# A fused decoder block: VectorE's waits on itself at the reader, score maxima as a step of their own, 20 filler products instead of 65, and the orders of all engines found anew

### What does this kernel compute?

```python
# B = 16 batches, T = 128 tokens, C = 128 channels, all float32
x = x + attn(layernorm(x))          # token-mixing with a recurrence over time
#   key, value = k_in @ wk.T, v_in @ wv.T; receptance = sigmoid(r_in @ wr.T)
#   (each input mixes a token with the one before it)
#   step: mo = max(mx, k + first); out = (e1*num + e2*v) / (e1*den + e2)
#         ms = max(mx + w, k); num, den = e1s*num + e2s*v, e1s*den + e2s
#   attn = (receptance * wkv) @ wo.T
x = x + xattn(layernorm(x), ctx)    # 16 heads of 8, 77 context rows of 96
#   softmax(q @ k.T * 8**-0.5) @ v, then @ Wo
x = x + ffn(layernorm(x))           # 8 experts, all of them computed, 128 -> 512 -> 128
#   gates = entmax15(xt @ Wr + br)  # over the 8 experts
#   out = sum_e gates[:, e] * (relu(xt @ W1[e] + b1[e]) @ W2[e] + b2[e])
```

### What does the change do?

A result of DVE that DVE itself reads is now waited for at the reader: `done` notes the count that an instruction brings, and `after` waits for it. Before, `link` waited right behind the instruction. Only some links are changed so; those inside `support`, `gates`, `weigh` and `stats` stay. The maximum over a tile of scores, first half of the step `scores`, is now a step `peak` with a place of its own in DVE's table. `WARM` goes from 65 to 20. The table of places of every engine is another one; the kinds of steps and their arithmetic are the same.

```diff
-ATTENTION_PARTS = ("scores", "turn_probs", "probs_v")
-WARM = 65
+ATTENTION_PARTS = ("scores", "peak", "turn_probs", "probs_v")
+WARM = 20
...
     "tensor": {
-        "warm": (0, 4, 5, 8, 11, 12, 13, 14, 15, 19, 20, 21, 22, 23, 28, 29, 30, 33, 34, 36, 37, 39, 40, 42, 43, 44,
-            46, 47, 48, 49, 50, 51, 52, 55, 56, 58, 60, 62, 63, 65, 66, 68, 69, 72, 75, 78, 79, 90, 92, 93, 97, 105,
-            107, 108, 111, 113, 115, 117, 118, 119, 124, 125, 126, 132, 135),
-        "turn0": (1, 7, 16, 41, 54, 59, 133, 435),
...
+        "turn0": (0, 5, 10, 18, 23, 39, 86, 388),
...
+        "warm": (4, 12, 20, 24, 25, 26, 27, 30, 31, 32, 33, 34, 40, 42, 43, 48, 60, 61, 78, 82),
...
-        "turn2": (114, 116, 208, 210, 272, 300, 357, 367, 423, 472, 517, 532, 615, 643, 658, 665),
+        "turn2": (76, 77, 162, 163, 233, 254, 312, 325, 375, 432, 470, 485, 571, 603, 613, 621),
...
     "vector": {
-        "turn2": (102, 103, 157, 158, 184, 201, 227, 233, 265, 300, 328, 337, 368, 376, 381, 386),
+        "turn2": (109, 111, 172, 173, 210, 226, 259, 268, 305, 347, 376, 387, 430, 440, 445, 450),
...
@@ DVE @@
+            made = {}
+            def done(st, ins):
+                chain[0] += 1
+                ins.then_inc(dve_step, 1)
+                made[st] = chain[0]
+            def after(st):
+                dve.wait_ge(dve_step, made[st])
@@ stats @@
                 if k == 0:
                     dve.wait_ge(x_in[g], 16)
+                elif k == 1:
+                    wait_moved(dve, ("mixed", g))
+                else:
+                    wait_moved(dve, ("attended", g, b))
@@ maximum; exponent, i == 0 and i == 2 @@
-                dve.wait_ge(maximum_ready, g + 1)
+                    dve.wait_ge(maximum_ready, g + 1)
@@ weighted, then its readers @@
-                link(v.tensor_tensor(now(ev[:, 0:n]), now(ex[:, 1, 0:n]), now(v_sb[:, 0:n]), ALU.mult))
+                done(st, v.tensor_tensor(now(ev[:, 0:n]), now(ex[:, 1, 0:n]), now(v_sb[:, 0:n]), ALU.mult))
...
+                after(("weighted", st[1]))
...
@@ mixed, attended @@
-                wait_moved(dve, st)
@@ scores @@
-            def scores(st):
+            def peak(st):
                 u = NQ * START[st[1]] + st[2]
                 dve.wait_ge(scores_full, u + 1)
                 s = bank_s[u % 2][:, 0:SQ].rearrange("p (h m) -> p h m", m=M)
-                link(v.tensor_reduce(smax[:, u % 2, :], s, AX_X, ALU.max))
+                done(st, v.tensor_reduce(smax[:, u % 2, :], s, AX_X, ALU.max))
+            def scores(st):
+                u = NQ * START[st[1]] + st[2]
+                s = bank_s[u % 2][:, 0:SQ].rearrange("p (h m) -> p h m", m=M)
+                after(("peak", st[1], st[2]))
```

More of the change, by code:

```diff
@@ L120 @@
     "sync": {
[L121 to L127, removed]
+        "load": (0, 5, 7, 11, 13, 16, 19, 20, 21, 23, 24, 31, 32, 33, 34, 41),
@@ L128 @@
+        "replicate": (1, 2, 3, 6, 9, 10, 25, 35, 39, 49, 54, 58, 59, 64, 65, 75),
+        "keys": (4, 8, 12, 28, 30, 36, 40, 47, 50, 55, 57, 60, 67, 71, 73, 80),
+        "stack": (14, 18, 22, 29, 37, 38, 44, 48, 52, 56, 61, 66, 68, 72, 74, 81),
+        "query": (15, 26, 42, 45, 51, 62, 69, 76),
+        "ask": (17, 27, 43, 46, 53, 63, 70, 79),
+        "store": (77, 78, 82, 83, 84),
     },
     "gpsimd": {
-        "stats0": (0, 1, 2, 3, 6, 7, 16, 28),
-        "exponent": (None, 4, None, None, None, 9, None, None, None, 14, None, None, None, 21, None, None, None, 30,
-            None, None, None, 97, None, None, None, 119, None, None, None, 136, None, None),
@@ L133 @@
[L133 to L137, removed]
[5 rows of a table removed]
+        "stats0": (0, 1, 2, 3, 6, 9, 16, 17),
+        "exponent": (None, 4, None, None, None, 8, None, None, None, 15, None, None, None, 22, None, None, None, 30,
+            None, None, None, 97, None, None, None, 121, None, None, None, 134, None, None),
@@ L143 @@
+        "denominator": (5, 13, 19, 29, 72, 111, 130, 148),
+        "split": (7, 10, 12, 14, 18, 20, 21, 24, 25, 26, 35, 44, 45, 50, 61, 70),
+        "stats1": (11, 23, 47, 69, 96, 127, 145, 157),
+        "stats2": (27, 28, 51, 57, 78, 88, 104, 106, 123, 137, 150, 155, 178, 187, 193, 195),
+        "hidden": (31, 32, 33, 34, 36, 37, 38, 39, 40, 42, 43, 46, 48, 49, 52, 53, 54, 55, 56, 58, 59, 60, 62, 63,
[5 rows of a table added]
             202, 203, 204, 205, 206, 208, 209, 210, 211, 212, 213, 214, 215, 216, 217, 218, 219, 220, 221, 222, 223,
@@ L144 @@
             224, 225, 226, 227, 228),
-        "support": (44, 71, 115, 165, 207),
+        "support": (41, 77, 115, 164, 207),
     },
     "scalar": {
[L148 to L166, removed]
@@ L167 @@
-        "hidden": (76, 77, 79, 80, 85, 86, 87, 90, 97, 99, 102, 110, 118, 119, 126, 131, 132, 133, 135, 141, 142,
[7 rows of a table removed]
-        "down": (91, 92, 93, 94, 104, 105, 106, 107, 127, 128, 129, 130, 136, 137, 138, 139, 145, 146, 147, 148, 157,
[5 rows of a table removed]
+        "turn0": (0, 8, 13, 25, 34, 42, 83, 333),
+        "key": (1, 12, 20, 33, 69, 234, 296, 345),
+        "value": (2, 11, 15, 38, 78, 266, 312, 364),
+        "exp": (3, 4, 5, 6, 18, 19, 24, 27, 30, 31, 35, 36, 61, 62, 64, 71, 79, 80, 123, 124, 255, 264, 265, 268,
+            326, 327, 338, 339, 353, 356, 358, 359),
@@ new lines @@
+        "receptance": (7, 22, 23, 39, 70, 271, 301, 357),
+        "keys": (9, 10, 16, 55, 75, 112, 121, 209, 222, 278, 282, 328, 361, 404, 416, 455),
+        "split": (14, 17, 21, 29, 32, 37, 43, 52, 54, 66, 74, 108, 109, 125, 143, 153),
+        "turn1": (26, 65, 133, 191, 246, 340, 391, 432),
+        "query": (28, 67, 137, 198, 249, 342, 392, 441),
+        "scores": (40, 41, 45, 46, 50, 51, 57, 58, 86, 87, 94, 97, 107, 111, 114, 116, 165, 166, 174, 175, 179, 180,
+            186, 193, 223, 224, 233, 235, 236, 237, 251, 253, 283, 291, 293, 294, 306, 310, 315, 329, 362, 363, 372,
+            374, 383, 384, 390, 394, 414, 415, 429, 438, 442, 443, 459, 460, 467, 469, 474, 480, 494, 495, 496, 497),
@@ new lines @@
+        "turn_probs": (44, 47, 48, 49, 53, 56, 59, 60, 95, 96, 100, 101, 110, 115, 117, 119, 168, 169, 177, 178, 182,
+            183, 195, 196, 229, 230, 243, 244, 247, 250, 254, 261, 285, 295, 298, 299, 313, 320, 324, 331, 369, 373,
+            378, 385, 388, 389, 393, 397, 421, 428, 439, 445, 446, 448, 466, 471, 479, 482, 484, 493, 500, 502, 509,
+            515),
+        "turn_heads": (63, 68, 122, 127, 185, 210, 260, 267, 309, 350, 395, 407, 468, 498, 512, 522),
+        "turn2": (72, 73, 146, 147, 206, 219, 272, 281, 323, 376, 405, 417, 486, 513, 521, 523),
@@ L181 @@
+        "hidden": (76, 77, 81, 82, 84, 85, 88, 89, 98, 99, 106, 113, 118, 120, 126, 132, 134, 135, 136, 142, 144,
[7 rows of a table added]
+        "down": (90, 91, 92, 93, 102, 103, 104, 105, 128, 129, 130, 131, 138, 139, 140, 141, 149, 150, 151, 152, 157,
[5 rows of a table added]
             526, 527, 535, 536, 537, 538, 543, 544, 545, 546, 551, 552, 553, 554, 558, 559, 560, 561, 567, 568, 569,
@@ L184 @@
     "tensor": {
-        "warm": (0, 4, 5, 8, 11, 12, 13, 14, 15, 19, 20, 21, 22, 23, 28, 29, 30, 33, 34, 36, 37, 39, 40, 42, 43, 44,
[3 rows of a table removed]
[L189 to L207, removed]
-        "turn_heads": (101, 106, 180, 184, 258, 282, 342, 351, 407, 446, 501, 524, 591, 626, 642, 659),
-        "attended": (103, 109, 183, 188, 261, 289, 348, 355, 410, 451, 504, 526, 602, 637, 647, 661),
@@ L210 @@
-        "turn2": (114, 116, 208, 210, 272, 300, 357, 367, 423, 472, 517, 532, 615, 643, 658, 665),
-        "router": (121, 213, 374, 540, 671),
-        "hidden": (122, 123, 127, 130, 134, 137, 142, 146, 147, 148, 157, 164, 169, 170, 182, 185, 189, 193, 196,
[7 rows of a table removed]
-        "down": (136, 138, 141, 145, 150, 151, 154, 156, 165, 174, 181, 186, 190, 191, 194, 199, 202, 203, 206, 207,
[7 rows of a table removed]
-        "gated": (187, 192, 197, 212, 219, 253, 274, 279, 292, 319, 337, 360, 379, 392, 402, 416, 425, 438, 450, 475,
-            487, 509, 534, 548, 570, 572, 588, 613, 625, 662, 667, 669, 690, 697, 711, 716, 725, 733, 739, 741),
+        "turn0": (0, 5, 10, 18, 23, 39, 86, 388),
@@ new lines @@
+        "key": (1, 9, 14, 22, 74, 268, 339, 399),
+        "value": (2, 8, 11, 28, 83, 304, 363, 417),
+        "receptance": (3, 16, 17, 29, 75, 311, 348, 411),
+        "warm": (4, 12, 20, 24, 25, 26, 27, 30, 31, 32, 33, 34, 40, 42, 43, 48, 60, 61, 78, 82),
+        "context": (6, 7, 13, 57, 79, 123, 133, 239, 258, 318, 326, 381, 416, 467, 481, 528),
+        "mixed": (15, 38, 116, 161, 248, 373, 431, 479),
+        "turn1": (19, 68, 144, 213, 284, 391, 451, 500),
+        "query": (21, 71, 152, 223, 288, 395, 454, 513),
@@ new lines @@
+        "scores": (35, 36, 37, 41, 46, 47, 54, 55, 88, 92, 94, 95, 101, 113, 114, 119, 178, 180, 185, 187, 193, 194,
+            200, 203, 252, 253, 259, 260, 267, 269, 279, 282, 316, 321, 323, 328, 345, 346, 357, 358, 413, 414, 418,
```

(100 more changed lines are left out.)

### What does the profiler show before the change?

The page is one execution under the profiler, slowest core; times in us unless marked ns, Lnnn a source line. Parts: engine busy times, 40 slices in busy tenths (PEclk is TensorE's granted clock), DMA queues, the critical chain, the costliest instruction groups (busy, mean ns, idle before and its releaser), DMA issues.

```text
span 367.5 us, 7321 instructions
## 1 busy us (share of the span) xinstructions
PE 347.8 (95%) x2130; PEld 302.9 (82%) x2130; DVE 270.5 (74%) x766; ACT 284.0 (77%) x650; POOL 250.6 (68%) x296
## 2 busy tenths in 40 slices
PE   2999999979989989999999999999999999999994
PEld 1788898979889989998788888888888877778873
DVE  7999998998898787699978777887637335937222
ACT  2444465787999889898889996888788984899992
POOL 3667735975887664485877676667576674798882
PEclk9999999999999999999999999999999998999999
DMA  6547463401824232232005222340230000000000
GB/s 203 158 111 189 142 126 107 128 21 56 183 66 73 87 73 52 88 71 62 1 3 121 50 57 69 64 129 0 88 90 0 2 0 2 29 0 2 2 0 30
DMA packets 32938, 25.12 MB, mean 68 GB/s; under 512 B 23073, under 2 KB 27649, under 8 KB 32898
## 3 DMA queue, kind: packets, MB, share of 16 engines
q1 hardware_dynamic: 32898, 24.64, 26.5%
HBM read 18.22 MB, written 6.41 MB: 67 GB/s over the span
## 4 chain that ended last, share of the span: by engine, by line
PE 78%; DVE 10%; DMA 3%; issue 2%; ACT 2%; POOL 2%; SPq 1%; DVEq 0%; ACTq 0%; POOLq 0%
PE bank_z L1296 8%; PE bank_y L1311 7%; PE bank_z L1298 7%; PE bank_z L1297 7%; PE bank_y L1313 7%; PE bank_y L1312 7%; PE bank_y L1258 6%; PE bank_o L1248 6%; PE bank_m L1231 4%; PE bank_m L1324 4%; PE bank_s L1222 3%; PE bank_o L1252 2%; PE bank_m L1175 2%; PE bank_m L1176 2%; DMA k_stack<-k_spill 2%
## 5 line engine op out<-in xcount | busy, mean ns | idle before, releaser
L618 POOL TENSOR_TENSOR hid_lo<-hid,hid_hi 128x512 fp32r<-128x512 f32 (+1 forms) x160 | 170.3, 1075 | 68.4 <-ACT hid L815 66.4
L811 ACT ACTIVATE hid_hi<-bank_z,pk 128x512 fp32r<-128x512 f32 (+1 forms) x160 | 96.9, 605 | 13.7 <-PE bank_z L1298 8.8
L815 ACT ACTIVATE hid<-bank_z,pk 128x512 f32<-128x512 f32 (+1 forms) x160 | 96.7, 604 | 1.3 <-POOL hid_lo L618 1.3
L1296 PE MATMUL bank_z<-x_hi,w_lo 128*128 128x512 f32 (+1 forms) x160 | 62.4, 390 | 1.2 <-ACT hid L815 1.1
L1311 PE MATMUL bank_y<-hid_hi,w_lo 128*128 128x512 f32 (+1 forms) x160 | 62.2, 389 | 0.7 <-POOL hid_lo L618 0.6
L1139 DVE SCALAR_TENSOR_TENSOR resid<-bank_m,gates,resid 128x128 f32<-128x128 f32 x128 | 36.5, 342 | 27.5 <-PE bank_m L1324 26.9
L1313 PE MATMUL bank_y<-hid_lo,w_hi 128*128 128x512 f32 (+1 forms) x160 | 56.1, 351 | 0.0
L1312 PE MATMUL bank_y<-hid_hi,w_hi 128*128 128x512 f32 (+1 forms) x160 | 56.1, 350 | 0.0
L1298 PE MATMUL bank_z<-x_hi,w_hi 128*128 128x512 f32 (+1 forms) x160 | 55.8, 349 | 0.0
L1297 PE MATMUL bank_z<-x_lo,w_hi 128*128 128x512 f32 (+1 forms) x160 | 55.7, 348 | 0.0
L1258 PE MATMUL bank_y<-pk 128*128 128x256 f32 x130 | 33.7, 384 | 6.7 <-DVE w_before L859 6.7
(11 more groups left out here) (125 smaller groups left out, 691.8 us busy)
## 6 DMA issues: line engine op xcount, KB each, us to landing
k_stack<-k_spill SPq DMA_DIRECT2D x16, 308.0 KB, 3.8
w_raw<-w SPq DMA_DIRECT2D x16, 256.0 KB, 3.0
q_stack<-q_spill SPq DMA_DIRECT2D x8, 384.0 KB, 3.4
k_stack<-k_spill SPq DMA_DIRECT2D x16, 154.0 KB, 4.0
q_spill<-q_parts SPq DMA_DIRECT2D x8, 256.0 KB, 2.1
k_spill<-k_parts SPq DMA_DIRECT2D x64, 19.2 KB, 1.9
resid<-x SPq DMA_DIRECT2D x8, 128.0 KB, 4.4
q_spill<-q_parts SPq DMA_DIRECT2D x8, 128.0 KB, 2.0
```

The lines of the kernel that those rows point to most:

```text
L618: nc.gpsimd.tensor_tensor(hid_lo[:, i % HIDS, 0:n], hid[:, i % HS, 0:n], hid_hi[:, i % HIDS, 0:n].bitcast(F32), ALU.subtract).then_inc(hid ...
L811: nc.scalar.activation(hid_hi[:, i % HIDS, 0:n], z, ACT.Relu, bias=bias)
L815: nc.scalar.activation(hid[:, i % HS, 0:n], z, ACT.Relu, bias=bias).then_inc(hid_ready, 1)
L1296: mm(z, w1_lo[:, at], hi, start=True, stop=False)
```

### How fast was the old version?

| what | before |
|---|---|
| median of 3 runs | 368.73 us (367.51 to 368.9) |
| the profiled execution | 369.25 us, span 367.5 us |
| PE busy | 347.8 us (95%) |
| PEld busy | 302.9 us (82%) |
| DVE busy | 270.5 us (74%) |
| ACT busy | 284.0 us (77%) |
| POOL busy | 250.6 us (68%) |
| granted TensorE clock, mean | 0.995 |

### Did it help?

The edit saved 2.7% of the run time.

| what | before | after |
|---|---|---|
| median | 368.78 us (367.51 to 368.9, 4 runs) | 358.85 us (357.82 to 359.92, 4 runs) |
| ratio, 95% interval | 1 | 0.9727 (0.9691 to 0.9763) |
| span of the profiled execution | 367.5 us | 358.1 us |
| mean granted TensorE clock | 0.995 | 0.999 |

What follows compares the result with a forecast made beforehand. The prediction took DVE, busy 54.7 of 59 us, to set the head's length, with dense PE work behind 80 us. 368.7 - 2.8 (head) - 1.0 (behind 80 us) = 364.9 us, predicted as 365 us, range 359 to 370 us.

Steps and rivals of the forecast that it cites:

- That PE's work behind 80 us is dense and the change takes none of it away: From 80 to 340 us, PE is busy 255.5 of 260 us with work that has readers; none of it goes.
- That the 45 fillers' 23 us are mostly not on the path and would turn into idle time: In the head, 7 to 66 us, removing 45 filler products, 23.3 us of PE, mostly leaves PE standing idle.
- the forecast said some 25: In the head, 7 to 66 us, PE work that has readers is only some 25 of 59 us.
- That VectorE can win only its own idle time up to 80 us, 5.5 us, and would win half: Up to 80 us, VectorE (DVE) keeps all instructions, so only 5.5 us idle can be won; about half, 2.8 us, expected.
- The 2.8 us that the forecast gave for the head: Up to 80 us, 2.8 us won from later waits, split maxima and shorter PE queues.
- That 1 us might be won behind 80 us: Behind 80 us, PE idles 4.5 us up to 340 us and 5.6 us in the tail; new order may win 1 us.
- The later waits: Up to 80 us, later waits of DVE on itself save time, as one part of the 2.8 us.
- The rival, that the clock falls with fewer fillers, near 373 us: In the head, the clock partly falls, 8 us of matmuls on DVE's path double: about 373 us; slower had chance 0.20.
- well under two thirds: In the head, PE's busy share with fewer fillers, from which the rival expected the granted clock to fall.

### Why was the prediction wrong?

Below, "old" is what the kernel before has and "new" what the changed kernel has; differences in us are those of the ratios to the kernel before, times 368.8 us.

**The main cause.** Most of the win is that of the new orders together with the few fillers that they can do with. With the old orders, and the 20 fillers and the late waits of the change, the kernel took 369.5 us. With 51 fillers in their place, which kept the clock at 1.00 up to 50 us, it took 367.8 us. The changed kernel, that differs from the first of these in its orders alone, takes 358.85 us. The new orders with late waits and 65 fillers took 366.6 us. So the new orders with late waits are worth 2.9 us with 65 fillers, and the orders alone 9.8 us with 20 fillers; the 45 fillers cost 7.2 us in the new orders, while taking them out of the old ones, at the early waits, made the kernel 4.4 us slower. The late waits have a part of some 3 us in the 9.9 us, told below.

**That PE's work behind 80 us is dense and the change takes none of it away: right.** The stretch from 80 to 340 us is as dense as before (256.6 for 255.5 of 260 us busy). The kernel ends sooner because it gets there with more done: at 140 us PE has 212.5 us ahead of it for 220.7 us.

**That the 45 fillers' 23 us are mostly not on the path and would turn into idle time: half right.** Up to 66 us PE spends 20.6 us less on fillers (31.07 - 10.47), but is busy only 12.1 us less (57.71 - 45.61); the other 8.5 us went to matmuls with a reader, which before had 26.6 us there (57.71 - 31.07, the forecast said some 25). The chain of work that ended last did run through the fillers before, for 24.0% of the first 90 us. Still, in the old orders nothing was won by taking them out: what lies on the chain is not what can be won. The likely reason, not tested by itself, is that VectorE, busy 54.7 of 59 us, was nearly as late. In the new orders the fillers would be in the way of VectorE: with 65 of them the first expert product started at 68.4 us, with 20 at 62.4 us.

**That VectorE can win only its own idle time up to 80 us, 5.5 us, and would win half: this step failed.** It took VectorE's busy time for the length of the head. VectorE's idle time from 7 to 80 us shrank by just 2.2 us, from 5.5 to 3.3 us, and yet PE had made 324 matmuls with a reader by 80 us, for 277 before: 47 of the 53 by which it leads at 140 us (1277 - 1224 left). What counts is not how much VectorE does in the head, but which of its steps come first and how soon PE can go on from them. The new orders bring the first expert product forward by 3.2 us, and between 66 and 80 us PE spends 3.9 us more on matmuls with a reader than before: it idled 1.8 us there (14 - 12.20) and spent 2.65 us on fillers, against 0.54 us and none now. The 2.8 us that the forecast gave for the head was this term; at 140 us the lead in work is 6.4 us, more than twice as large.

**That 1 us might be won behind 80 us: too small in these two profiles, in part by chance.** 1.3 us are idle time behind 140 us (227.5 - 220.7 = 6.8 us before, 218.1 - 212.5 = 5.6 us after, by the spans). Up to 1.7 us more are a fall of the granted clock around 304 to 312 us, which the profile before has and the one after has not. Two kernels with the old orders and 51 fillers held 1.00 there, so this part isn't shown to be due to the change.

**The later waits: right in sign.** Put back right behind each instruction, with all else as in the change, the kernel took 362.55 us, some 3 us more. It came with a lower granted clock, 0.84 from 15 to 26 us, so not all of it need be the waits themselves. The Trainium skill, "VectorE: DVE Perf Modes", section "The DRAIN you can't avoid", has eight copies in a row take as long with a semaphore behind each as with one behind the last. By that rule moving the waits would change nothing. No run here times bare copies, but in this kernel, where other work stood between the writer and its reader, the next instruction of VectorE started some 0.12 us sooner with the wait at the reader (read behind six maxima of the recurrence), and the measurement decides.

**The rival, that the clock falls with fewer fillers, near 373 us: not in the changed kernel, but in others with 20 fillers.** With the old orders and waits and 20 fillers the kernel took 373.5 us, and the clock stood at 0.50, the 1.2 GHz level, for most of 19 to 26 us, after PE had done almost nothing for 2 us, and from 46 to 52 us after a wait of 3.2 us. That this is near the rival's 373 us is luck, as that sum was made for the new orders. With the new orders and early waits the clock fell for a shorter time. The profile of the changed kernel kept 1.00 in each stretch from 0 to 340 us with PE busy 45.6 of 59 us in the head; the rival had reckoned with well under two thirds, as if no other work moved into the fillers' place. The Trainium skill, "TensorE: Matmul & The Clock Gate", section "Part 1: The HAM clock gate", has the lower rate as the default that activity lifts. The traces agree at the start: in the changed kernel pairs of 256-column matmuls start 0.86 us apart up to 12.2 us and 0.43 us apart soon behind.

**What stays open.** All engines' tables changed together and were not tried one by one, so it isn't shown whose order, VectorE's or PE's, brings the larger part, nor how the 3 us of the waits divide between the waits themselves and the clock. No run has the old orders with 20 fillers at a clock that stayed at 1.00; that the clock hid a large win there is argued against only by the run with 51 fillers.

### What carries over to other kernels?

Filler work that keeps a clock up and an order of steps belong together: removing 45 fillers from the old order cost 4.4 us, putting them back into the new one 7.2 us. So after such a change search the order again, and judge each part in the order that it will run in. And where the busiest engine of a stretch is not the one that bounds the rest of the kernel, don't take its idle time for the most that can be won: count how much useful work of the bounding engine is done by the end of the stretch, since an order can raise it at nearly the same busy time.

### What did the runs show of the hardware?

- Equal busy time in the head came with different clocks. In the changed kernel PE waited 2.01, 1.49 and 1.75 us between 28 and 38.5 us, and the granted clock was 1.00 throughout; in the kernel with the old orders, early waits and 20 fillers a wait of 2.04 us before 19.3 us was followed by 0.50. PE was busy 45.61 us and 45.65 us up to 66 us in these two, in the latter with matmuls that ran longer.
- Late in the kernel before, with PE busy 3.43 of 4 us and then 4.00 of 4 us, the clock was 0.73 and 0.85 in two stretches of 4 us. Of four other kernels with the old orders two, with 51 fillers, held 1.00 there, and two, with 20 fillers, fell to 0.63 from 308 to 312 us.
- The row of the granted clock doesn't show the slow start. It says 1.00 from the beginning, while in the changed kernel matmuls of 256 columns started at half their later rate up to 12.2 us.
